# Routing chunk by chunk behind the layer norm, shifted GpSimd operands, and another order in a linear attention

### Which function is being tuned?

```python
x = x + 0.5 * L0_ffn(layernorm(x))   # mixture of experts, m = 0
x = x + L0_attn(layernorm(x))        # Mamba: gated state scan, 256 channels x 16 states
x = x + 0.5 * L0_ffn(layernorm(x))   # the same experts again, m = 1
x = x + 0.5 * L1_ffn(layernorm(x))   # soft mixture, 64 experts x 32 slots
x = x + L1_attn(layernorm(x))        # gated linear attention, 16 heads of 8
x = x + 0.5 * L1_ffn(layernorm(x))

def L0_ffn(xt):                      # 8 experts, top 2, capacity 1024
    scores = softmax(xt @ wg)
    gates, idx = top_k(scores, 2)    # gates divided by their sum
    m = one_hot(idx) as (2 * tokens, 8)      # all first choices, then all second ones
    loc = sum((cumsum(m, axis=0) - 1) * m)   # the token's place in its expert
    valid = loc < cap
    disp[idx, loc] += xt * valid
    out = relu(disp @ w1 + b1) @ w2 + b2
    return sum_k gates_k * valid_k * out[idx_k, loc_k]

def L1_attn(x):                      # per head: S is 8 x 8
    q, k = silu(x @ Wq), silu(x @ Wk);  v = x @ Wv
    f, g = sigmoid(x @ Wf1 @ Wf2), sigmoid(x @ Wg1 @ Wg2)
    S = f * S + outer(k, v);  o = (q * scale) @ S     # step by step in time
    return (rmsnorm_per_head(o * g) * norm_weight) @ Wo
```

### What was edited?

In both expert layers the first choice is routed in five stretches of chunks, (0), (1, 2), (3, 4), (5, 6) and (7), between the normalisations; a carried count per expert takes the place of the one long prefix. The second choice follows as one piece, and the scatters wait for their stretch alone. In the second expert layer this happens while the Mamba output is projected and normalised, and GpSimd does not wait for the other engines before it starts on the scatters. The slot table of the first layer and its table of outputs are cleared with rows eight times as wide from a zeroed stretch, and the second half of the input is loaded behind the first clear. `Cs` moves by two words in each partition, `q_s`, `k_s` and `rms` by two words against the other buffers. In the linear attention the residual addition and its norm statistics (`attended`) stand behind the last scan of a loop instead of before it, the forget gate's projection stands before that of the queries, and the copies of gates and queries into PSUM before `ln_scale`.

```diff
+ROUTES = ((0, 1), (1, 3), (3, 5), (5, 7), (7, 8))
+R = len(ROUTES) + 1
+CHOOSE, LOCATE = {2: 0, 4: 1, 6: 2}, {3: 0, 5: 1, 7: 2}
+ODD = 2
...
-        Cs = XT[:, 2:4, CONV_PAD:]
+        Cs = XT[:, 2:4, 1:1 + TIME]
...
+        cut.at += ODD
         q_s = cut([2, TIME])
         k_s = cut([2, TIME])
+        rms = cut([2, CHUNK])
+        cut.at += 8 - ODD
...
-        cut.at += 336
         vb = cut([NB, TIME])
-        cut.at += 336
         kv = cut([NKV, TIME])
...
+            def clear_wide(t, name):
+
+                n = 8 * t.shape[1]
+                sp_.dma_start(t.rearrange("(p a c) d -> p a (c d)", p=P, c=8),
+                              blank[:, 0:n].unsqueeze(1).to_broadcast([P, SLOTS // P // 8, n])).then_inc(sem(name), 16)
+
+            tokens_in(0)
+            tokens_in(1)
             for dst, src in loads[0]:
                 sp_.dma_start(dst, src).then_inc(sem("consts0"), 16)
+            sp_.wait_ge(sem("prepared"), ZEROED)
+            clear_wide(disp[0], "disp_zero")
+            tokens_in(2)
+            tokens_in(3)
...
             def experts(m, k):
                 pool.wait_ge(sem("disp_zero"), 16 * (m + 1))
-                pool.wait_ge(sem("ln_keep"), CHUNKS * (m + 1))
-                for q in range(K):
-                    hold(pool, sem("slots"), K * m + q + 1)
-                    for t in range(TILES):
+                for q, r, c0, c1 in [(0, r, *ROUTES[r]) for r in range(R - 1)] + [(1, R - 1, 0, CHUNKS)]:
+                    hold(pool, sem("slots"), R * m + r + 1)
+                    hold(pool, sem("ln_keep"), CHUNKS * m + c1)
+                    for t in range(PER_CHUNK * c0, PER_CHUNK * c1):
...
             output_term(SCANS - 1)
-            stage_end(pool, 2)
+            pool.drain().then_inc(sem("stage"), 1)
             experts(1, 2)
...
+            def choose(m, r, q=0):
+
+                c0, c1 = ROUTES[r] if q == 0 else (0, CHUNKS)
+                ts = slice(PER_CHUNK * c0, PER_CHUNK * c1)
+                n = PER_CHUNK * (c1 - c0)
+                if q == 0:
+                    dve.wait_ge(sem("logits"), (R - 1) * m + r + 1)
+                src = bank_of(r, q)[:, ts, :]
+                revb = rev[:, :].unsqueeze(1).to_broadcast([P, n, E])
+                mq = mask[:, q, :].rearrange("p (t e) -> p t e", e=E)[:, ts, :]
+                chain(dve.tensor_reduce(g1[q][:, ts], src, AX, ALU.max))
+                chain(dve.tensor_tensor(g8[0][:, ts, :], src, over(g1[q][:, ts], E), ALU.is_equal))
+                chain(dve.tensor_tensor(g8[1][:, ts, :], g8[0][:, ts, :], revb, ALU.mult))
+                chain(dve.tensor_reduce(rank[:, q, ts], g8[1][:, ts, :], AX, ALU.max))
+                dve.tensor_tensor(mq, g8[1][:, ts, :], over(rank[:, q, ts], E), ALU.is_equal).then_inc(sem("masks"), 1)
+                dve.wait_ge(sem("masks"), R * m + r + 1)
+                if q == 0:
+                    chain(dve.scalar_tensor_tensor(g8[2][:, ts, :], mq, LOWEST, src, ALU.mult, ALU.add))
+
+            def locate(m, r, q=0):
...
+                dve.wait_ge(sem("counts"), R * m + r + 1)
+                by_e = incl[:, 0:n * E].rearrange("p (e t) -> p e t", t=n)
+                here = loc[:, 0:n * E].rearrange("p (t e) -> p t e", e=E)
+                chain(dve.tensor_tensor_scan(incl[:, 0:n * E], segments(n), pbank(5)[:, TILES * E:TILES * E + n * E], 0.0,
+                                             ALU.mult, ALU.add))
+                chain(dve.tensor_tensor(here, incl[:, 0:n * E].rearrange("p (e t) -> p t e", t=n),
+                                        pbank(5)[:, 0:n * E].rearrange("p (t e) -> p t e", e=E), ALU.add))
+                if r:
+                    chain(dve.tensor_tensor(here, here, carry.unsqueeze(1).to_broadcast([P, n, E]), ALU.add))
+                    chain(dve.tensor_tensor(carry, carry, by_e[:, :, n - 1], ALU.add))
+                else:
+                    chain(dve.tensor_copy(carry, by_e[:, :, n - 1]))
...
+            def route_rest(m):
+                for r in (3, 4):
+                    choose(m, r)
+                    locate(m, r)
+                choose(m, R - 1, 1)
+                locate(m, R - 1, 1)
...
                 ln_statistics(2, c)
+                if c in LOCATE:
+                    locate(1, LOCATE[c])
                 if c:
                     ln_apply(2, c - 1, (c - 1) % 2)
+                if c in CHOOSE:
+                    choose(1, CHOOSE[c])
             ln_apply(2, CHUNKS - 1, 1)
+            route_rest(1)
             stage_end(dve, 2)
...
                 scan(n + 6)
+                scan(n + 7)
+                query_term(n + 6)
                 if b:
                     attended(2 * b - 2)
                     attended(2 * b - 1)
-                scan(n + 7)
-                query_term(n + 6)
...
+            stream(1, lambda c: ln_turn(2, c, c % 2, 6), lambda c: project_out(c + 3) if c + 3 < CHUNKS else None)
...
                 if coming:
                     project_kq(b + 1, 0)
-                if b:
-                    sum_heads(n - 1)
-                if coming:
-                    project_kq(b + 1, 1)
+                    project_fg(b + 1, 0)
                 else:
                     mean_square(2)
                 sum_heads(n)
                 if coming:
-                    project_fg(b + 1)
+                    project_kq(b + 1, 1)
+                    project_fg(b + 1, 1)
```

More of the change, by code:

```diff
@@ L129, in build @@
         mean_w = sb("mean_w", [P, P])
-        ones64 = sb("ones64", [P, K * TILES])
+        segs = sb("segs", [P, 44 * E])
         eps = sb("eps", [P, 1])
@@ L197, in build @@
         empty = cut([YR, PER_CHUNK])
+        carry = cut([E])
         y_at = cut([YR * PER_CHUNK], U32)
+        blank = yg[:, :, :, :].rearrange("p a b d -> p (a b d)")[:, 0:8 * ROW]
         diag_g = cut([K * TILES, P])
@@ L243, in build @@
         sq = cut([2, CHUNK])
-        rms = cut([2, CHUNK])
         nrm = cut([2, CHUNK])
@@ L333, in build, with segments @@
         ZEROED, BIAS_SPLIT, U_PADDED = 1, 2, 3
+        def segments(n):
+            at = {4: 0, 8: 4 * E, TILES: 12 * E}[n]
+            return segs[:, at:at + n * E]
         def unit(g):
@@ L343, in _, with tokens_in @@
         def _(sp_):
-            for b in range(BATCH):
+            def tokens_in(b):
                 sp_.dma_start(X[:, PER_BATCH * b:PER_BATCH * (b + 1), :],
                               a["L0_attn_x"][b].rearrange("(j p) d -> p j d", p=P)).then_inc(sem(f"row_in{b}"), 16)
+            def clear_wide(t, name):
[4 more added lines that the diff above has]
+            tokens_in(1)
             for dst, src in loads[0]:
                 sp_.dma_start(dst, src).then_inc(sem("consts0"), 16)
+            sp_.wait_ge(sem("prepared"), ZEROED)
+            clear_wide(disp[0], "disp_zero")
+            tokens_in(2)
+            tokens_in(3)
             def clear(t, name):
@@ L372, in experts @@
                 if m == 0:
-                    clear(ytok[0], "ytok_zero")
+                    clear_wide(ytok[0], "ytok_zero")
                     sp_.wait_ge(sem("prepared"), BIAS_SPLIT)
@@ L469, in _ @@
             pool.memset(mean_w[:, :], 1.0 / P).then_inc(sem("ones"), 1)
-            pool.memset(ones64[:, :], 1.0).then_inc(sem("ones"), 1)
+            pool.memset(segs[:, :], 1.0).then_inc(sem("ones"), 1)
+            pool.wait_ge(sem("ones"), 3)
+            for n in (PER_CHUNK, 2 * PER_CHUNK, TILES):
+                pool.memset(segments(n).rearrange("p (e t) -> p e t", t=n)[:, :, 0:1], 0.0).then_inc(sem("ones"), 1)
             pool.memset(eps[:, :], EPS).then_inc(sem("ones"), 1)
@@ L976, in _ @@
             sigmoid_kq(0, 0)
-            sigmoid_kq(0, 1)
             sigmoid_f(0)
             forget_bank(0)
+            sigmoid_kq(0, 1)
             sigmoid_g(0)
@@ L987, in _ @@
                         squares(b - 1)
+                    sigmoid_f(b + 1)
                     sigmoid_kq(b + 1, 1)
-                    sigmoid_f(b + 1)
                     sigmoid_g(b + 1)
@@ L998, in _ @@
                     both(ln_turned, b - 2)
+                if b + 1 < BATCH:
+                    forget_bank(b + 1)
+                    query_bank(b + 1)
                 if b:
@@ L1022, in _ @@
             chain = Chain(dve, "dve_chain")
-            dve.memset(zero[:, :], 0.0).then_inc(sem("prepared"), 1)
+            dve.memset(zero[:, :], 0.0)
+            dve.memset(blank, 0.0).then_inc(sem("prepared"), 1)
             chain(dve.memset(XT[:, :, 0:CONV_PAD], 0.0))
@@ L1057, in ln_apply, with bank_of @@
                 ins.then_inc(sem("ln_x"), 1)
+            incl, loc, _ = run
+            place, base, slot, far = (g64[j].rearrange("p (a b) -> p a b", b=TILES) for j in (0, 3, 4, 5))
+            def bank_of(r, q):
+                return pbank((7, 4)[r % 2])[:, 0:TILES * E].rearrange("p (t e) -> p t e", e=E) if q == 0 else g8[2]
+            def choose(m, r, q=0):
[15 more added lines that the diff above has]
```

(107 more changed lines are left out.)

8 lines of the change are left out of this document (1 added, 7 removed).

### Where does the old version spend its time?

How to read it: one execution, slowest core, us unless ns; L and a number is a source line. 1 busy time by engine, 2 the same in 40 slices (tenths; PEclk the granted TensorE clock), 3 DMA queues, 4 the chain that set the end, 5 groups by cost and what they waited for, 6 DMA issues and landing times.

```text
span 2385.1 us, 23154 instructions
## 1 busy us (share of the span) xinstructions
PE 1940.8 (81%) x6362; PEld 954.4 (40%) x6384; DVE 1611.6 (68%) x2079; ACT 1034.4 (43%) x1548; POOL 1250.4 (52%) x772
## 2 busy tenths in 40 slices
PE   3079676888888704977999899997876999989998
PEld 3047531333333502764444444443333444444443
DVE  6023476999999721328999856664785999946554
ACT  3222186555555331215555454442434555553332
POOL 1735202999999264543999700000974999900000
PEclk9999895999999956989999999998888999999999
DMA  9323292555554121334000000001531100000000
GB/s 163 119 78 106 91 145 72 176 174 173 174 174 171 35 62 50 106 116 102 1 0 0 0 1 1 0 0 50 171 106 53 36 0 0 0 1 5 9 9 13
DMA packets 122928, 163.41 MB, mean 69 GB/s; under 512 B 11378, under 2 KB 90557, under 8 KB 122726
## 3 DMA queue, kind: packets, MB, share of 16 engines
q1 hardware_dynamic: 114662, 146.23, 22.7%
q0 software_dynamic: 8192, 16.30, 2.0%
HBM read 124.89 MB, written 38.15 MB: 68 GB/s over the span
## 4 chain that ended last, share of the span: by engine, by line
PE 50%; issue 17%; POOL 15%; DVE 10%; DMA 3%; ACT 3%; POOLq 0%; SPq 0%; DVEq 0%; ACTq 0%
PE ps L1825 9%; PE ps L1798 9%; PE ps L1554 5%; POOL arena L535 5%; PE ps L1754 5%; PE ps L1564 4%; PE ps L1744 4%; PE ps L1680 3%; POOL slot_inputs L481 2%; PE ps L1799 2%; POOL arena L514 2%; DMA slot_inputs<-zero 2%; POOL arena L571 2%; POOL arena L577 1%; DVE arena L1275 1%
## 5 line engine op out<-in xcount | busy, mean ns | idle before, releaser
L543 POOL TENSOR_TENSOR arena<-arena 128x1024 f32<-128x1024 f32 x128 | 244.9, 1914 | 78.1 <-DVE arena L1322 71.8
L1744 PE MATMUL ps<-c_phiT,arena 128*128 128x512 f32 x512 | 265.8, 601 | 8.7 <-ACT arena L784 5.3
L1798 PE MATMUL ps<-XT,c_phiT 128*128 (+1 forms) x512 | 261.8, 593 | 0.9
L1754 PE MATMUL ps<-arena 128*128 128x512 f32 x512 | 241.2, 594 | 5.7 <-POOL arena L535 5.7
L535 POOL TENSOR_TENSOR arena<-arena 128x1024 f32<-128x1024 f32 x128 | 244.8, 1914 | 0.0
L509 POOL TENSOR_TENSOR arena<-XT,arena 128x1024 f32<-128x1024 f32 x86 | 171.9, 2041 | 138.9 <-DMA arena<-input_gates 138.9
L571 POOL TENSOR_TENSOR arena<-arena 128x1024 f32<-128x1024 f32 x32 | 74.7, 2351 | 309.6 <-DMA arena<-value_rows 309.6
L1825 PE MATMUL ps<-arena 128*128 128x512 f32 x512 | 227.4, 603 | 11.1 <-DVE arena L1388 11.1
L798 ACT ACTIVATE arena<-ps 128x1024 f32<-128x1024 f32 x128 | 131.2, 1025 | 213.1 <-PE ps L1745 213.1
L1388 DVE TENSOR_TENSOR arena<-arena 128x4096 f32<-128x4096 f32 x32 | 140.2, 4422 | 120.5 <-ACT arena L864 120.5
L857 ACT ACTIVATE arena<-ps,c_phi_bc 128x512 f32<-128x512 f32 x256 | 174.8, 687 | 90.8 <-PE ps L1799 82.8
(11 more groups left out here) (225 smaller groups left out, 3554.7 us busy)
## 6 DMA issues: line engine op xcount, KB each, us to landing
arena<-input_gates SPq DMA_DIRECT2D x128, 512.0 KB, 4.1
arena<-value_rows SPq DMA_DIRECT2D x32, 512.0 KB, 4.8
slot_inputs<-zero SPq DMA_DIRECT2D x2, 4128.0 KB, 38.3
arena<-slot_inputs SPq DMA_DIRECT2D x32, 258.0 KB, 2.9
arena<-in_L_ffn_w SPq DMA_DIRECT2D x32, 256.0 KB, 3.7
token_outputs<-zero SPq DMA_DIRECT2D x2, 4096.0 KB, 34.8
arena<-token_outputs SPq DMA_DIRECT2D x16, 512.0 KB, 7.4
X<-in_L_attn_x SPq DMA_DIRECT2D x4, 512.0 KB, 6.1
```

What stands on the lines that cost most here:

```text
L543: pool.tensor_tensor(Ed[:, r, :].rearrange("p (n q) -> p n q", q=PSLOT), Lc[:, r, :].rearrange("p (n q) -> p n q", q=PSLOT), over(mD[:, r, ...
L1744: pe.matmul(pbank(2 * h + c), xts[:, r // 2, :], phiT[:, at:at + CHUNK], start=True, stop=False)
L1754: ins = pe.matmul(pbank(4 + 2 * h + c), xns[:, r // 2, :], Dd[:, r, CHUNK * c:CHUNK * (c + 1)], start=start, stop=stop, skip_group_check=True)
L1798: pe.matmul(pbank(t % 4), phiT[:, P * t:P * (t + 1)], xt(b, c), start=True, stop=False)
```

### What were the times without the change?

| | |
|---|---|
| time, median of 3 runs | 2386.73 us (2385.13 to 2390.76) |
| the profiled execution's own time | 2386.93 us |
| its span | 2385.1 us |
| busy: TensorE / VectorE / GpSimd / ScalarE | 81% / 68% / 52% / 43% |
| scatter into the slot table (L481), 128 instructions | 124.9 us busy, 135.4 us idle before them |
| `k_s` times `vb` (L571), 32 instructions | 74.7 us busy, 309.6 us idle before them |
| VectorE's scans of the Mamba layer into the arena (L1275), 86 instructions | 192.4 us busy, mean 2275 ns, 6.2 us idle before them |

### What was expected?

The prediction took both expert layers to wait for 64 scatters issued by GpSimd, and GpSimd's products to slow the scan and linear attention. Gains of 11 + 29 + 6 + 10 = 56 us gave 2330 us, between 2308 and 2352.

### Did it help?

The kernel now needs 2.3% less time.

The kernel after the change took 2331.47 us (median of 4 runs, 2330.40 to 2333.07) beside 2387.20 us of the kernel before on the same chip: a ratio of 0.9766, with a 95% interval of 0.9749 to 0.9782, so 2.3% faster. The profiled execution took 2333.07 us, with a span of 2331.2 us.

The account below looks back on a forecast made before the run.

Parts of the forecast that it names:

- The first expert layer: First expert layer: wide clear lands near 32 us, scatters end near 118 instead of 129.5 us, 11 us gained.
- The dry spell: First expert layer: scatters run dry once for some 5 us while the late chunks are normalised and routed.
- The second expert layer: Second expert layer: streamed first slots ready near 816 us, scatters end near 901 instead of 930 us, 29 us gained.
- The state scan: Mamba state scan: shifted Cs brings GpSimd's products from 2.22 towards 2.0 us; with VectorE nearly full, 6 us gained.
- The linear attention: Linear attention: shifted operands bring GpSimd's products from 2.35 towards 2.0 us; with new norm and forget-gate order, 10 us gained.
- The prediction's fear: State scan and linear attention: shifted operands make GpSimd and VectorE hinder each other more; part of the 2392 us case.
- the two large terms: Both expert layers: earlier scatters gain 11 us in the first and 29 us in the second.
- The way to the other side: Short chained VectorE operations delay second choices, shifted operands hinder engines: about 2392 us; slower 0.03.

### Why was the prediction right in its sum, and wrong in three of its terms?

**The main cause of the 2.3% is that the scatters start before the routing has ended.** Each expert layer issues 64 scatters at 1.28 us each, some 82 us of GpSimd, and the experts wait for the last one. After the change the row starts while VectorE still normalises, and once 4 are out the other 60 follow within 77.3 us with no wait of over 1.0 us: the first expert layer's stretch became 23.75 us shorter and the second's 21.14, together 44.9 of the 53.9 us. With only GpSimd's early start taken away again in the second expert layer, its stretch went from 110.4 to 144.4 us and the kernel from 0.977 to 0.990 of the time before, though the routing stayed streamed. (144.4 is longer than the 131.5 us of before, because the kernel before let its scatters start when the first choice was numbered, and this one made them wait for both.)

**The first expert layer: right step, half the size.** The prediction gave 11 us, from a clear of the slot table that lands near 32 us and scatters that run dry once for 5 us. The clear landed at 19.4 us, 12.6 us sooner, and this is nearly all of the 12.75 us by which the term was short. The transfer of 4128 KB took 39.4 us in rows of 516 bytes and 13.4 us in rows of 4128 bytes, that is 107 and 315 GB/s (14.5 us where only the rows were widened and all input loads stayed ahead of it); a start at 8.55 us, as before, and a landing at 32 would be about 180 GB/s. The dry spell came (4.98 us), partly by luck: the second stretch's slots were numbered at 28.6 us, so behind a clear that landed at 32 there would have been none. The Trainium skill, on its page "DMA: Bandwidth & Descriptors", section "Specifications", gives 512 bytes as the least transfer for line rate, that is the full rate. The trace doesn't agree: at 516 bytes its rate is a third of that at 4128 bytes. The gain needs both halves of the change. Streamed routing with the old narrow clear left the experts' start at 134.7 us (134.8 before), because the scatters still waited for the clear; the wide clear without streaming moved it to 126.9 us, because they then waited for the whole first choice, numbered at 39.9 us; both together moved it to 111.1. In the chain of waits no wait for the clear is left.

**The second expert layer: right step, too large by 8 us.** The prediction took 848.9 us as the time of the first slot numbers. That row was VectorE's last instruction of the *second* choice; the same line had numbered the first choice at 841.23, and the first scatter went out at 842.33. So the old scatters ended at 924 us and not at 930, which takes 6 us off the gain. The other 2 us come from the new kernel: its last scatter ended 106.0 us behind the start of the output projection, and the forecast was 104.3. A gap of 5.74 us behind the first four scatters, between the first stretch and the second, is more than the some 3 us of idling that the forecast times leave room for. The other forecast times of the new kernel held: first scatter 18.2 us behind the start of the output projection (19.3 forecast), second choices ready before the first 32 scatters are through.

**The state scan: the mechanism was there, the gain was not.** The prediction let the shift of `Cs` bring GpSimd's products with it from 2.22 to 2.0 us, held back by a full VectorE, and counted 6 us. The stretch kept its length (490.9 before, 491.7 after). The mean of 2.22 us hid two kinds: 2.05 us with one half (plane) of the buffer, 2.40 us with the other, in turn, and the scan's step followed them, 5.87 and 6.22 us. The shift of both planes by two words only made the slow one fast and the fast one slow. With one plane put back where it was all products took 2.00 us, nearly all steps 5.86, the stretch 482.9 us and the kernel 2324.65 (0.973 of the time before, against 0.977). So GpSimd's product was on the path, as assumed; that a shift of both planes helps was the false step, and the mean of a group of two kinds was the row that misled.

**The linear attention: right size, by two causes and not one.** I gave 10 us to the offsets and the new order of norm and gates together; the stretch fell by 12.0. The offsets did what they promised per product (2.35 to 2.00 us, 52 products) and took 19.6 us off GpSimd, but they alone shorten the stretch by only 3.8 us, and the order alone by 6.1. Putting back the offsets costs 5.9 us, putting back the order 8.2. The prediction's fear that the shifted operands make GpSimd and VectorE hinder each other more did not come true: VectorE's busy time in the stretch is 125.7 us with them and 132.6 with the old ones. Since the work of both engines got shorter, it is not shown by which of them the offsets' gain came. In the chain of waits around this stretch GpSimd's products were the largest lines of any engine before the change (18.7 and 15.8%); after it VectorE's scan is the largest (14.4%).

**The sum came out by cancellation.** Measured less forecast, the terms are off by -12.75 (first expert layer), +7.9 (second), +6.7 (state scan) and -2.0 us (linear attention), and 2.3 us were lost in the stretches between: -53.9 measured in the two profiled executions (-55.7 by the medians), -56 forecast. That the sum came so close is luck; the mechanism of the two large terms is not. The way to the other side, many short VectorE operations that delay the second choices, exists but did not bite: the streamed routing ends 57.8 us behind the start of the output projection instead of 52.2, while the scatters need until 106 us in any case.

### What carries over to other kernels?

When one engine must issue a long row of equal instructions and another stage waits for the last, what counts is when the row starts and whether it ever runs dry; feed it in pieces, first piece small, and don't mind if the producer's total gets longer. Before you take one of two waits away, look how late the second one ends: streaming and the early clear were worth 0.2 and 7.9 us alone and 23.75 together. Split a group's mean by buffer before you reckon with it, since 2.22 us was 2.05 and 2.40 in turn.

### What did the runs show of the hardware?

- In the state scan and the linear attention GpSimd's product of two 128x1024 f32 operands took 2.00 or 2.35 us by where an operand starts. Counted in words from the start of the buffer that holds `Cs`, starts at 2057 and 3082 gave 2.00 us, and 2055 and 3084 gave 2.35 us (with the other buffers as they lie after the change; before it the two kinds took 2.00 and 2.36 us at the start of the scan and 2.05 and 2.40 later, and what made these 0.05 us is open). In the linear attention a shift of `k_s` and `q_s` by two words against the other operand brought 2.35 down to 2.00.
- One clear of 4128 KB from one core took 39.4 us in rows of 516 bytes and 13.4 us in rows of 4128 (14.5 us at the same place behind all input loads).
- An indirect scatter of one tile occupied GpSimd for 0.97 us, with 0.30 us before the next, in both layers. It was no slower while VectorE worked beside it: in the second layer after the change 60 scatters started within 76.3 us, one each 1.28 us but for a single wait of 1.00 us, and VectorE was busy for 24.5 of the first 32 us. Before the change 64 scatters started within 80.7 us, one each 1.28 us, and VectorE stood all but idle in the last 74 of them (busy for 0.8 us).
